# Four edits to the order of vector-engine work in a ten-tile pipelined layer kernel

### What is the reference?

```python
summed = jax.ops.segment_sum(h[src], dst, num_segments=n)       # graph part: gather rows, add by target node
...
q = (hidden @ Wq.T + bq).reshape(b, s, H, QD)                   # H = 8 heads, QD = 256
q = (q - mu) / jnp.sqrt(var + 1e-05) * ln_g + ln_b
s0 = jnp.einsum('bshq,eq->bshe', _l2norm(q0), _l2norm(keys0))   # 256 scores for each half of the query
s1 = jnp.einsum('bshq,eq->bshe', _l2norm(q1), _l2norm(keys1))
sc0, ix0 = jax.lax.top_k(s0, K)                                 # K = 16
sc1, ix1 = jax.lax.top_k(s1, K)
cs = (sc0[..., :, None] + sc1[..., None, :]).reshape(b, s, H, K * K)
ci = (ix0[..., :, None] + ix1[..., None, :]).reshape(b, s, H, K * K)
fs, pos = jax.lax.top_k(cs, K)
fi = jnp.take_along_axis(ci, pos, axis=-1)                      # expert index, 0 to 510
w = jax.nn.softmax(fs, axis=-1)
act = jax.nn.gelu(jnp.einsum('bsd,bshkd->bshk', hidden, expert_down[fi]), approximate=False)
out = jnp.einsum('bshk,bshko->bso', act * w, expert_up[fi])
```

### What does the change do?

1. `load_bounds` is split from `onehots`. In iterations 0 to 5 the three register loads for the next iteration stand behind the second `Lh` one-hot of this one.
2. In iteration 0 the vector engine sorts heads 0 to 3 of tile 1 at the place where it sorted head 0 alone; iteration 1 begins with head 4, and `apply_weights` stands behind that head there.
3. `place_codes` (the codes that GpSimd adds up) stands ahead of `sum_up` (the residual sum of tile n2) and no longer behind it. GpSimd's `index_sums` and ScalarE's `normalize_rows` and `spread_codes` change places to match. On TensorE a transpose and the norms of head pair 2 change places.
4. For the last tile the `Lh` and `Hh` one-hots, the 63 matmuls and the reduction are cut in two parts, tokens 0 to 31 and the others of each half.

```diff
@@ -506,10 +506,10 @@
                 if n is not None:
                     squares(n, 1)
                     stats(n, 3)
+                if p is not None:
+                    index_sums(i)
                 if n2 is not None:
                     inverse_deviation(n2)
-                if p is not None:
-                    index_sums(i)
                 if n is not None:
                     squares(n, 2)
                 if m is not None:
@@ -686,13 +686,13 @@
                     spread_codes(cur, 3)
                 affine(n, 2)
                 normalize(n, 3)
-                if n2 is not None:
-                    normalize_rows(n2)
                 if p is None and cur is not None:
                     exponentials(cur)
                 if p is not None:
                     spread_codes(cur, 0)
                     spread_codes(cur, 1)
+                if n2 is not None:
+                    normalize_rows(n2)
                 scores_out(n, 2, cur)
                 affine(n, 3)
                 if p is not None:
@@ -873,10 +873,13 @@
             dve.wait_ge(pads_ready, 1)
             dve.wait_ge(ecol_loaded, 32)
 
-            def onehots(m):
-                first = dve.value_load(bounds[0:1, 0, ds(m, 1)], min_val=0, max_val=NC)
-                groups = dve.value_load(bounds[0:1, 1, ds(m, 1)], min_val=0, max_val=GROUPS_MAX)
-                before = dve.value_load(bounds[0:1, 2, ds(m, 1)], min_val=0, max_val=GROUPS_MAX * NT)
+            def load_bounds(m):
+                return (dve.value_load(bounds[0:1, 0, ds(m, 1)], min_val=0, max_val=NC),
+                        dve.value_load(bounds[0:1, 1, ds(m, 1)], min_val=0, max_val=GROUPS_MAX),
+                        dve.value_load(bounds[0:1, 2, ds(m, 1)], min_val=0, max_val=GROUPS_MAX * NT))
+
+            def onehots(m, loaded=None):
+                first, groups, before = loaded or load_bounds(m)
                 with dve.Fori(0, groups) as n:
                     k = before + n
                     slot = k % RING
@@ -971,10 +974,14 @@
                 dve.wait_ge(nrm_ps, n * 4 + 5)
                 nc.vector.tensor_scalar(nrm[:, :], norms, LEAST_NORM ** 2, None, ALU.max).then_inc(nvar_ready, 1)
 
-            def pair_and_weigh(i, n, n2, ahead):
+            held = [None]
+
+            def place_codes(i):
                 dve.wait_ge(topk_done, i * H + H)
                 nc.vector.tensor_tensor(topif, topi, place_code[:, :, :].unsqueeze(2).to_broadcast([T, 2, H, TK]),
                                         ALU.add).then_inc(topif_ready, 1)
+
+            def pair_and_weigh(i, n, n2, ahead, following):
                 dve.wait_ge(nrstd_ready, i + 1)
                 k = done(nc.vector.tensor_tensor(top, top, nrm[:, :].rearrange("p (f h) -> p f h", f=2).unsqueeze(3)
                                                  .to_broadcast([T, 2, H, TK]), ALU.mult))
@@ -1035,7 +1042,8 @@
                 nc.vector.tensor_tensor(fs, fs, esum[:, :].unsqueeze(2).to_broadcast([T, H, TK]),
                                         ALU.mult).then_inc(w_ready, 1)
                 if n is not None:
-                    sort_scores(n, 0)
+                    for h in range(4 if i == 0 else 1):
+                        sort_scores(n, h)
                     norms_out(n)
                 if ahead is not None:
                     invert(ahead)
@@ -1055,13 +1063,20 @@
                 k_h = done(nc.vector.tensor_tensor(Hh[:, 2, :, :, :], hi16.unsqueeze(1).to_broadcast([128, HI, 2, 64]),
                                                    iotaH, ALU.is_equal))
                 need(k)
-                for a in range(2):
-                    nc.vector.tensor_tensor(Lh[:, a, :, :], lo16[:, a, :].unsqueeze(1).to_broadcast([128, LO, 64]),
-                                            iotaL, ALU.is_equal)
-                    if a == 0:
-                        need(k_h)
-                    last = nc.vector.tensor_tensor(Hh[:, a, :, :, :], Hh[:, 2, :, :, :],
-                                                   (wh16, wl16)[a].unsqueeze(1).to_broadcast([128, HI, 2, 64]), ALU.mult)
+                for t0, t1 in ((0, 64),) if n is not None else ((0, 32), (32, 64)):
+                    for a in range(2):
+                        nc.vector.tensor_tensor(Lh[:, a, :, t0:t1],
+                                                lo16[:, a, t0:t1].unsqueeze(1).to_broadcast([128, LO, t1 - t0]),
+                                                iotaL[:, :, t0:t1], ALU.is_equal)
+                        if a == 0:
+                            need(k_h)
+                        elif following is not None:
+                            held[0] = load_bounds(following)
+                        last = nc.vector.tensor_tensor(
+                            Hh[:, a, :, :, t0:t1], Hh[:, 2, :, :, t0:t1],
+                            (wh16, wl16)[a][:, :, t0:t1].unsqueeze(1).to_broadcast([128, HI, 2, t1 - t0]), ALU.mult)
+                    if t1 < 64:
+                        last.then_inc(onehot3, 1)
                 last.then_inc(onehot3, 1)
                 if ahead is not None:
                     add_neighbours(ahead, need, done)
@@ -1071,12 +1086,16 @@
                 dve.wait_ge(W_ps, p + 1)
                 dve.wait_ge(gelu_ready, p + 1)
                 gelu = gelu2[:, p % 2, :].rearrange("p (j t) -> p j t", t=T)
-                for a in range(2):
-                    c = min(HP, T - HP * a)
-                    for g in range(2):
-                        k = done(nc.vector.tensor_reduce(
-                            GT[64 * g:64 * g + 64, :, HP * a:HP * a + c],
-                            W_out[64 * a:64 * a + 64, 0:c, :, a, :, g].rearrange("p t s j -> p j t s"), AX.X, ALU.add))
+                for half in range(2 if p == NT - 1 else 1):
+                    if half:
+                        dve.wait_ge(W_ps, p + 2)
+                    for a in range(2):
+                        q0, q1 = 32 * half, min(HP, T - HP * a) if half or p < NT - 1 else 32
+                        for g in range(2):
+                            k = done(nc.vector.tensor_reduce(
+                                GT[64 * g:64 * g + 64, :, HP * a + q0:HP * a + q1],
+                                W_out[64 * a:64 * a + 64, q0:q1, :, a, :, g].rearrange("p t s j -> p j t s"), AX.X,
+                                ALU.add))
                 need(k)
                 last = nc.vector.scalar_tensor_tensor(out=GT, in0=GT, scalar=1.0 / WSCALE, in1=gelu, op0=ALU.mult,
                                                       op1=ALU.mult)
@@ -1164,18 +1183,19 @@
             def iteration(i, p, n, n2, m, m2):
                 if p is None:
                     onehots(m)
-                for h in range(1, H):
+                for h in range(4 if i == 1 else 1, H):
                     if p is not None:
                         sort_scores(i, h)
-                    if p is not None and h == (1 if m is not None else 2):
+                    if p is not None and h == (4 if i == 1 else 1 if m is not None else 2):
                         apply_weights(p)
                         if m is not None:
-                            onehots(m)
+                            onehots(m, held[0])
+                place_codes(i)
                 if n2 is not None:
                     if p is not None:
                         dve.wait_ge(out_ps, p + 1)
                     sum_up(n2, need, done)
-                pair_and_weigh(i, n, n2, m)
+                pair_and_weigh(i, n, n2, m, m2)
                 clear_steps(count[0])
                 count[0] = 0
 
@@ -1433,8 +1453,8 @@
                 transpose_queries(n, 2)
                 inner(n, cur, p)
                 scores(n, 2)
+                transpose_queries(n, 3)
                 query_norms(n, 2)
-                transpose_queries(n, 3)
                 scores(n, 3)
                 if m is not None:
                     sum_rest(m)
@@ -1450,6 +1470,9 @@
                 pe.wait_ge(G_ready, p + 1)
                 pe.wait_ge(sc_ready, min(p * 8 + 17, NT * H + 1))
                 for q in range(HP):
+                    if p == NT - 1 and q == 32:
+                        last.then_inc(W_ps, 1)
+                        pe.wait_ge(onehot3, p + 2)
                     last = nc.tensor.matmul(ps[:, 3 + q // 16, 32 * (q % 16):32 * (q % 16) + 32], Lh_flat[:, q::64],
                                             Hh[:, 0:2, :, :, q].rearrange("p s q a -> p s a q"), start=True, stop=True)
                 last.then_inc(W_ps, 1)
```

### Where does the old version spend its time?

How to read it: one execution, slowest core, us unless ns; L and a number is a source line. 1 busy time by engine, 2 the same in 40 slices (tenths; PEclk the granted TensorE clock), 3 DMA queues, 4 the chain that set the end, 5 groups by cost and what they waited for, 6 DMA issues and landing times.

```text
span 989.5 us, 14300 instructions
## 1 busy us (share of the span) xinstructions
PE 842.9 (85%) x4021; PEld 509.7 (52%) x4051; DVE 749.5 (76%) x2708; ACT 305.0 (31%) x685; POOL 410.8 (42%) x547
## 2 busy tenths in 40 slices
PE   1999989999989989989989989989899897893405
PEld 1444544565647465556555646655555565562203
DVE  4887272010348846999999999999999999999992
ACT  1233000010135351362262442523622634334020
POOL 3554255354041466445455554654454522221010
PEclk9999989999998899998997998989979988796656
DMA  9733656465630043434334334434343200000000
GB/s 218 256 129 127 216 190 202 138 203 188 206 125 12 1 146 113 145 118 121 114 97 127 107 101 140 154 100 145 118 124 110 97 1 12 1 11 1 11 0 11
DMA packets 30017, 109.67 MB, mean 111 GB/s; under 512 B 4056, under 2 KB 7500, under 8 KB 28532
## 3 DMA queue, kind: packets, MB, share of 16 engines
q0 software_dynamic: 14400, 70.79, 22.8%
q1 hardware_dynamic: 14494, 37.09, 11.5%
q10 hardware_dynamic: 1046, 0.87, 0.4%
HBM read 94.65 MB, written 14.08 MB: 110 GB/s over the span
## 4 chain that ended last, share of the span: by engine, by line
PE 40%; DVE 35%; issue 11%; DMA 5%; POOL 5%; ACT 1%; DVEq 1%; POOLq 1%; ACTq 0%
PE ps L1213 9%; PE ps L1352 7%; DVE arena L954 5%; DVE side L953 5%; PE ps L1453 4%; DVE side L949 4%; DVE side L958 4%; PE ps L1244 4%; DVE side L961 4%; PE ps L1299 3%; DMA arena<-planes,islot 3%; PE ps L1279 3%; POOL arena L404 3%; DVE GT L1077 2%; PE ps L1325 1%
## 5 line engine op out<-in xcount | busy, mean ns | idle before, releaser
L404 POOL DMA_INDIRECT arena<-planes,islot x180 | 192.4, 1069 | 98.7 <-issue 45.8
L1352 PE MATMUL ps<-wbig,yT 128*125 128x512 f32 x320 | 150.3, 614 | 1.4 <-ACT yT L603 1.4
L1244 PE MATMUL ps<-arena 128*128 128x512 bf16 x510 | 124.1, 377 | 2.2
L1352 PEld LDWEIGHTS ps<-wbig,yT 128*125 128x125 f32 x320 | 60.9, 196 | 70.9 <-issue 68.6
L1387 PE MATMUL ps<-knT,side 128*125 128x256 f32 x320 | 81.4, 400 | 12.3 <-ACT side L630 12.3
L1453 PE MATMUL ps<-arena 128*128 128x32 f16 x630 | 61.9, 287 | 24.4 <-issue 16.6
L1387 PEld LDWEIGHTS ps<-knT,side 128*125 128x125 f32 x320 | 61.2, 197 | 28.8 <-ACT side L630 14.6
L1453 PEld LDWEIGHTS ps<-arena 128*128 128x128 f16 x630 | 60.9, 235 | 26.9 <-issue 18.6
L1213 PE MATMUL ps<-wbig,arena 128*125 128x512 f32 x160 | 72.1, 603 | 2.7 <-ACT arena L544 1.6
L640 ACT ACTIVATE arena<-ps 125x512 f32<-125x512 f32 x80 | 46.1, 593 | 89.1 <-PE ps L1387 88.8
L884 DVE TENSOR_TENSOR arena<-iotaN,ecol 128x768 f16 x30 | 27.3, 955 | 60.3 <-PE ps L1244 46.0
(11 more groups left out here) (227 smaller groups left out, 1601.7 us busy)
## 6 DMA issues: line engine op xcount, KB each, us to landing
wbig<-in_w_ffn SPq DMA_DIRECT2D x5, 1024.0 KB, 11.4
wbig<-in_w_first SPq DMA_DIRECT2D x4, 1024.0 KB, 17.9
planes<-arena SPq DMA_DIRECT2D x10, 375.0 KB
arena<-planes,islot POOLq DMA_INDIRECT x180, 4.6
x_kept<-arena SPq DMA_DIRECT2D x10, 250.0 KB
arena<-R_kept SPq DMA_DIRECT2D x10, 250.0 KB
arena<-x_kept SPq DMA_DIRECT2D x10, 250.0 KB
arena<-q_kept SPq DMA_DIRECT2D x10, 250.0 KB, 13.0
```

The source lines that it names most:

```text
L404: nc.gpsimd.indirect_dma_start(rows[:, u, :], None, planes[:, :], bass.IndirectOffsetOnAxis(ap=islot[:, s, u:u + 1], axis=0)).then_inc(row ...
L1244: last = nc.tensor.matmul(ps[:, 7, :], d_ap, rows[:, u, D * j:D * j + D], start=False, stop=False, skip_group_check=True)
L1352: nc.tensor.matmul(ps[0:T, j % 2, :], yT[:, k, :], WqT[:, j, k, :], start=(k == 0), stop=False)
```

### What were the times without the change?

| | before |
|---|---|
| time, median of 3 runs | 996.6 us (992.18 to 999.45) |
| profiled launch, its time / its span | 991.32 us / 989.5 us |
| TensorE matmul (PE) busy | 842.9 us, 85% |
| vector engine (DVE) busy | 749.5 us, 76% |
| GpSimd (POOL) busy | 410.8 us, 42% |
| ScalarE (ACT) busy | 305.0 us, 31% |
| DVE busy in 709 to 772 us of the span | 60.12 us of 63 |
| DVE busy in 838 to 893 us of the span | 54.36 us of 55 |
| DVE busy in 893 to 950 us of the span | 56.36 us of 57 |
| PE busy in 893 to 950 us of the span | 17.18 us of 57, granted clock 0.59 |
| the chain that ended last, by engine | PE 40%, DVE 35%, issue 11%, DMA 5%, POOL 5%, ACT 1% |

### Did it help?

The edit saved 1.1% of the run time.

| | before | after |
|---|---|---|
| time, median of 9 runs | 996.6 us (991.37 to 999.45) | 982.65 us (981.08 to 988.59) |
| ratio after to before, 95% interval | | 0.989 (0.9868 to 0.9913) |
| profiled launch, its time / its span | 991.32 / 989.5 us | 981.4 / 979.6 us |

A forecast was written before the change was run, and what follows sets the result against it. The prediction took the vector engine to set the loop's pace, with TensorE close behind. Its terms, 9 + 6 + 1.5 + 3.5 = 20 us off 996.6, gave 977 us, 8 times in 10 between 967 and 988.

The forecast's parts named there:

- four terms: Hidden register loads 9 us, moved sorts 6, earlier codes 1.5, split last tile 3.5; together 20 us off 996.6.
- The vector engine sets the pace with TensorE close behind: Loop: 65.0 us vector work and 63.4 us matmuls in 68.0 us; saved vector time should reach the end if TensorE keeps up.
- The hidden register loads: Ahead of the neighbour one-hots, iterations 1 to 6: hiding 1.74 us idle each gives 10.4 us, of which 9 counted.
- The three early sorts: Three sorts of 3.67 us, 11.0 us in all, moved into the vector engine's wait for the norms; 6 us counted.
- The fear that they would delay the first expert block: Early sorts hold up tile 0's one-hots, where TensorE has only 5.2 us free; so 6 of 11.0 us counted.
- The earlier codes: Codes handed over 1.9 us earlier shorten no vector work, only start GpSimd's gathers sooner: 1 to 2 us in all.
- The last tile: Half the one-hots and half the reduction go under 6.2 us of matmuls: 2.9 + 1.4 less some 0.8, 3.5 us.
- The rival: TensorE, 4.6 us free per steady iteration, becomes the limit and its 0.92 clock falls: about 990 us; no chance of its own.

### Why the prediction came out as it did

The prediction was 977 us, 20 us less than before, and the kernel took 982.65 us, about 11 us less by the ratio of 0.989. The direction was right; of its four terms one had the right size, one was too large, and two brought nothing that a run shows. That the time came as near as it did is in part luck: a gain that the prediction did not name made up for some of what was missing.

**The main cause of the gain** is that in the loop two limits lay side by side at 68 us a period, and the change moved both. One is the vector engine, saturated by its work and by three register loads that leave it idle for 1.8 us. The other is TensorE's cycle: some 37 to 38.5 us of matmuls back to back, then a chain from its transposes of queries through ScalarE's spread of the expert codes to the one-hots that its expert matmuls wait for. Exchanging a transpose with the norms on TensorE cut the chain from 29.57 to 28.65 us in three of the six periods; in the others TensorE waited longer for gathered rows and the chain took 29.4 to 29.8 us. Hiding the loads alone in the kernel before gave only 2.3 us of the loop, the changed kernel without hidden loads lost the loop's whole gain (408.7 us against 407.8 before), and with the exchange alone put back it lost 4.5 of the 7.0 us. Both together gave 7.0 us. Of these 7.0 us, 2.1 lie in the matmuls that run back to back in both kernels, where only the clock can differ (mean granted clock of the loop 0.93 before, 0.94 after); whether the change or the launch brought that, no run separates. The last tile gave another 3.65 us.

Point by point:

- *The vector engine sets the pace with TensorE close behind, so vector time saved anywhere in the loop reaches the end.* This step failed. It was read from busy sums: 65.0 us of vector work and 63.4 us of matmuls in 68.0 us. But nearly all of the 4.6 us in which TensorE did not work were waits inside its own cycle (2.1 us for gathered rows, 1.1 for ScalarE, 0.8 for the last one-hot, 0.3 more for ScalarE), not room. With 6.5 us of vector work left out of each iteration, the loop of the kernel before became shorter by 1.3 us of 408, in one launch.
- *The hidden register loads are worth 9 us.* The mechanism was right, the idle 1.8 us went in every iteration, but it paid only up to the other limit: hidden alone in the kernel before, the loads gave 3.7 us by the ratio and 2.3 us in the loop; put back in the changed kernel, they cost 6.5 us by the ratio.
- *The three early sorts are worth 6 us.* No run shows a gain from them: with them put back to their old place the kernel took 980.87 us, ratio 0.9879 against 0.989. They filled the 10.74 us wait for the norms, and 10.0 us of waits appeared in the next iteration, 3.2 for TensorE's output and 6.8 for ScalarE's spread. The fear that they would delay the first expert block is not borne out: it starts at 388.73 us without them and at 389.04 with them, and this start varies by 6 us over the launches.
- *The earlier codes are worth 1 to 2 us.* Nothing that shows: two kernels with hidden loads and the old order on TensorE, which differ in the loop only in the codes and the sorts, had loops of 405.28 and 405.50 us. The end of the spread is set by the step ahead of it in ScalarE's queue.
- *The exchange of transpose and norms* had no term at all. The prediction named neither it nor the 1.1 us for which TensorE waited for ScalarE there in each iteration. It turned out to be the half of the loop's gain without which the loads give little: undone alone in the changed kernel, it cost 5.6 us by the ratio and 4.5 us in the loop.
- *The last tile gives 3.5 us.* It gave 2.65 us ahead of the last matmuls and 1.0 us behind their start, 3.65 in all; every kernel with the one-hots and matmuls in halves had a last period of 51.4 us and both without the halves 54.1, as long as all sorts were done.
- *The rival, that TensorE becomes the limit and its clock falls.* Its first half is what happened. Its second did not: the mean granted clock was 0.93 in the loop before and 0.94 after.

The sorts and the codes had made 7.5 us of the sum, the loads lost most of theirs, and the unnamed exchange gave some back: so 20 became 11.

### What carries over to other kernels?

Busy time near the period on two engines does not say which one sets it: an idle time inside a cycle of waits is not slack. Take a few microseconds of work away from the suspected engine in a throwaway kernel; if the period stays, price no saving on that engine by itself. Work moved into an idle stretch pays only if the engine has no later wait that swallows the lead: look at what it must receive next, before counting the gap. And in a queue in program order, ask what the neighbour's queue holds between your result and the one that is waited for: here a transpose brought 0.8 us forward on TensorE made ScalarE finish a copy for the vector engine 0.7 us sooner.

The Trainium skill, page "Perfetto Trace Analysis", section "Optimization Strategy", advises to find the gaps on the chosen engine and the semaphore behind each, and to make those dependencies start sooner. The runs agree: the exchange did that to the 1.10 us gap of TensorE, which is 0.45 us now. The Trainium skill, page "Perfetto Trace Analysis", section "Identifying the Most-Contended Engine", takes occupancy as the measure for the vector engine and has the engine with the highest one optimized first. Here the vector engine was busy for 95.6% of the loop before (389.89 of 407.79 us), and taking a tenth of its work away shortened the loop by 0.3%, so the measurement goes against optimizing by occupancy alone.

### What did the runs show of the hardware?

- Three register loads on the vector engine cost 1.81 us of idle time, 0.60 us each, when they stand ahead of an instruction that needs them. Placed behind an issued one-hot of 2.28 us, ahead of the next instruction, they cost nothing visible: the next instruction of the vector engine starts at 655.24 us, without a gap behind the one-hot that runs from 653.04 to 655.32. The Trainium skill, page "DMA: Bandwidth & Descriptors", section "Latency and other measured facts", gives about 600 ns as the floor of a `tensor_load`; the trace agrees.
- The same stretch of matmuls back to back took 36.93 us at a granted clock of 0.91 and 38.25 us at 0.87, in two periods of the launch with the loads hidden alone, with TensorE busy for all but 0.15 us of either. That is as much as the change's gain in a period. The changed kernel with a part of the sorts left out had one period of 72.45 us, in which the clock was 0.85 in the second part of the period, where its other five had 0.94 to 1.00: less vector work, and a longer time in that launch.
- GpSimd's instructions stretch beside the vector engine's one-hots. A copy of six index columns takes 0.19 us in most places, and 1.68 us when it starts during the first one-hot. GpSimd in the changed kernel, then the vector engine:

```profile
650.89 1.68 POOL L399 COPY islot<-arena 128x6 uint32 x1
653.48 2.78 POOL L404 DMA_INDIRECT arena<-planes,islot  x1 [0.91 <-POOL islot L399]
```

```profile
650.24 2.29 DVE L1068 TENSOR_TENSOR arena<-side,arena 128x4096 f16<-128x4096 f16 x1
...
653.04 2.28 DVE L1068 TENSOR_TENSOR arena<-side,arena 128x4096 f16<-128x4096 f16 x1
```

The copy ends at 652.57 us, 0.04 us after the one-hot's end at 652.53, and the issue of a gather under the second one-hot takes 2.78 us instead of 0.95. The Trainium skill, page "SBUF — State Buffer", section "A bandwidth-pool intuition that's wrong (but worth ruling out)", says that of GpSimd and a vector instruction that uses two ports one is fully blocked until the other is done, and not that both are slowed. The ends fit that: the copy's as above, and the gather's issue ends at 656.26 us, 0.94 us after the second one-hot's end at 655.32, close to the 0.95 us that such an issue takes elsewhere. No run here shows whether these one-hots are of that kind, and none took them away to test it.
